# An LSTM on one core: bias first on the load queue, x products spread over the last 56 steps, later x behind Wh

**Profile.** One profiled execution on the slowest core, in us unless ns is written; L12 is line 12 of the kernel. 1 busy time (PEld: TensorE's weight loads), 2 busy tenths in 40 slices (PEclk: granted clock), 3 DMA queues, 4 the chain that ended last, 5 costly groups with the idle time before them and its releaser, 6 DMA issues.

```text
span 708.2 us, 28913 instructions
## 1 busy us (share of the span) xinstructions
PE 687.1 (97%) x12096; PEld 365.3 (52%) x12096; DVE 418.2 (59%) x1830; ACT 253.2 (36%) x818; POOL 1.6 (0%) x8
## 2 busy tenths in 40 slices
PE   6999999999999999999999999999999999999974
PEld 1334555555555555555555555555555555555531
DVE  4787566655655566565555556555565655656544
ACT  3466762333333233332323333233333323333211
POOL 0000000000000000000000000000000000000000
PEclk8999999999999999999999999999999999999987
DMA  9950000000000000000000000000000000000000
GB/s 333 411 233 17 11 17 18 10 18 18 10 16 15 15 7 15 15 7 15 15 13 9 15 15 7 15 15 7 15 15 15 7 15 15 7 15 15 17 10 16
DMA packets 13046, 26.05 MB, mean 37 GB/s; under 512 B 1488, under 2 KB 9808, under 8 KB 11984
## 3 DMA queue, kind: packets, MB, share of 16 engines
q1 hardware_dynamic: 12816, 25.24, 9.6%
q10 hardware_dynamic: 192, 0.26, 0.1%
HBM read 17.10 MB, written 8.39 MB: 36 GB/s over the span
## 4 chain that ended last, share of the span: by engine, by line
PE 97%; DVE 1%; DMA 1%; ACT 0%; ACTq 0%; issue 0%; DVEq 0%
PE z L162 97%; DMA bias_raw<-in_bias 1%; ACT ifo L245 0%; DVE c L382 0%; DVE hT_hi L405 0%; DVE c L375 0%; DVE cT L385 0%; ACTq L239 0%; DVE ig L378 0%; DVE oT L387 0%; ACT z L255 0%; DVE hT_lo L411 0%; DVE hT L407 0%; DVEq L43 0%; DVEq L404 0%
## 5 line engine op out<-in xcount | busy, mean ns | idle before, releaser
L375 DVE TENSOR_TENSOR c<-ifo,c 128x128 f32<-128x128 f32 x128 | 37.5, 293 | 250.8 <-ACT ifo L245 250.8
L245 ACT ACTIVATE ifo<-z 128x256 f32<-128x256 f32 x128 | 49.3, 385 | 341.5 <-PE z L162 341.5
L162 PE MATMUL z<-wh_hi,hT_hi 128*32 128x512 f16 x1936 | 127.8, 381 | 9.0 <-DVE hT_hi L405 9.0
L162 PE MATMUL z<-wh_lo,hT_hi 128*32 128x512 f16 x1936 | 129.1, 384 | 0.0
L162 PE MATMUL z<-wh_hi,hT_lo 128*32 128x512 f16 x1936 | 128.9, 383 | 0.0
L162 PE MATMUL z<-wx_hi,x_hi 128*32 128x512 f16 x1936 | 127.0, 379 | 0.0
L162 PE MATMUL z<-wx_hi,x_lo 128*32 128x512 f16 x1936 | 127.0, 379 | 0.0
L162 PE MATMUL z<-wx_lo,x_hi 128*32 128x512 f16 x1936 | 127.0, 379 | 0.0
L162 PEld LDWEIGHTS z<-wh_hi,hT_hi 128*32 128x32 f16 x1936 | 57.3, 97 | 58.0 <-DVE hT_hi L405 13.1
L252 ACT ACTIVATE tanhcT<-cT 128x64 f32<-128x64 f32 x256 | 51.5, 248 | 94.0 <-DVE cT L385 94.0
L162 PEld LDWEIGHTS z<-wh_hi,hT_lo 128*32 128x32 f16 x1936 | 58.7, 98 | 48.0 <-issue 2.7
(11 more groups left out here) (48 smaller groups left out, 358.3 us busy)
## 6 DMA issues: line engine op xcount, KB each, us to landing
x_all<-in_xT SPq DMA_DIRECT2D x16, 512.0 KB, 18.2
out_y<-y SPq DMA_DIRECT2D x64, 128.0 KB, 1.7
wx<-in_wx SPq DMA_DIRECT2D x4, 1024.0 KB, 11.1
wh<-in_wh SPq DMA_DIRECT2D x4, 1024.0 KB, 18.9
bias_raw<-in_bias ACTq DMA_DIRECT2D x4, 64.0 KB, 6.4
hT<-in_h0T SPq DMA_DIRECT2D x1, 64.0 KB, 13.3
```

Of the source, the lines that this page charges most:

```text
L162: mm = pe.matmul(z[u][j * B:(j + 1) * B, :], stationary[:, cols + kc * B:cols + (kc + 1) * B], moving[:, kc * W + j * G:kc * W + (j + 1) * ...
L245: nc.scalar.activation(ifo[:, 0:2 * HS], z[u][:, 0:2 * HS], ACT.Sigmoid, scale=unscale).then_inc(if_ready, 1)
L375: nc.vector.tensor_tensor(c[:, :], ifo[:, HS:2 * HS], c[:, :], ALU.mult).then_inc(fc_ready, 1)
```

**Timings so far.**

| what | value |
|---|---|
| time, median of 3 (lowest to highest) | 710.57 us (710.54 to 710.63) |
| profiled execution: its time, its span | 710.01 us, 708.2 us |
| PE busy | 687.1 us, 97% of the span |
| DVE, ACT busy | 418.2 us (59%), 253.2 us (36%) |
| chain that ended last | PE z L162 97%, DMA bias_raw<-in_bias 1% |
| first products with x | start at 10.29 us |
| granted PE clock, 6 to 12 and 12 to 20 us | 0.74, 0.77 |
| granted PE clock, 20 to 680 us | 1.00 |
| granted PE clock, 680 to 690, 690 to 700, 700 to 708.2 us | 0.74, 0.84, 0.71 |

**Computes.**

```python
xz = jnp.einsum('ntd,dk->ntk', x, Wx) + b      # x 32 x 128 x 512, Wx 512 x 2048
def step(carry, xz_t):
    prev_h, prev_c = carry
    ai, af, ao, ag = jnp.split(xz_t + prev_h @ Wh, 4, axis=1)
    i, f, o, g = sigmoid(ai), sigmoid(af), sigmoid(ao), tanh(ag)
    next_c = f * prev_c + i * g
    next_h = o * jnp.tanh(next_c)
    return (next_h, next_c), next_h
_, hs = jax.lax.scan(step, (h0, c0), swapaxes(xz, 0, 1))   # 128 steps, c0 = 0
return x + jnp.swapaxes(hs, 0, 1)
```

**Change tried.** The bias is laid out for all 128 partitions on the host and loaded by SP, as its first DMA. The x of steps 0 to 4 is the second; then come Wx, h0, Wh and the x of steps 5 to 7. SP then waits until the last piece of Wh has landed, and issues the x of steps 8 and on. The last of the eight PSUM banks is opened by 13 rounds of four matmuls with zeros instead of one. ScalarE's mean over the first eight steps of x moves from before the splits of Wh into step 0. The last seven blocks of eight steps leave TensorE's loop and are unrolled; in each of the steps 79 to 126 eleven x products follow the h products instead of twelve, so that the lead of x falls from five steps to one.

```diff
+    XU = 3 * KC
+    SPREAD = (AHEAD - 1) * XU
+    TAIL = 7 * U
+    OPEN = 13
...
-            load_x(0)
+            sp.dma_start(bias_raw[:, :], bias).then_inc(bias_loaded, 16)
+            sp.dma_start(x_all[:, 0:AHEAD * XC], xT[:, 0:AHEAD, :]).then_inc(x_first, 16)
             for n in range(2):
                 for kc in range(KC):
                     sp.dma_start(w32[n][:, kc * W:(kc + 1) * W], (wx, wh)[n][:, kc, :]).then_inc(w_loaded[n][kc], 16)
                 if n == 0:
                     sp.dma_start(hT[:, :], h0T).then_inc(h0_loaded, 16)
+            sp.dma_start(x_all[:, AHEAD * XC:XM * XC], xT[:, AHEAD:XM, :]).then_inc(x_loaded[0], 16)
+
+            sp.wait_ge(w_loaded[1][KC - 1], 16)
             for n in range(1, NX):
                 load_x(n)
...
-            def x_part(t, u):
-                pe.wait_ge(seeded, t + 1)
-                pe.wait_ge(xs_lo, split_count(t))
-                product(u, x_hi, w_hi[0], u * XC, False)
-                product(u, x_hi, w_lo[0], u * XC, False)
-                product(u, x_lo, w_hi[0], u * XC, False)
+            def x_part(t, u, first=0, count=XU):
+                if first == 0:
+                    pe.wait_ge(seeded, t + 1)
+                    pe.wait_ge(xs_lo, split_count(t))
+                for i in range(first, first + count):
+                    if i < KC:
+                        product_kc(u, x_hi, w_hi[0], u * XC, i, False)
+                    elif i < 2 * KC:
+                        product_kc(u, x_hi, w_lo[0], u * XC, i - KC, False)
+                    else:
+                        product_kc(u, x_lo, w_hi[0], u * XC, i - 2 * KC, False)
...
             for i in range(U):
-                for j in range(NS):
-                    mm = pe.matmul(z[i][j * B:(j + 1) * B, :], zeros[:, 0:B], zeros[:, 0:G], start=True, stop=True)
+
+                for k in range(OPEN if i == U - 1 else 1):
+                    for j in range(NS):
+                        mm = pe.matmul(z[i][j * B:(j + 1) * B, :], zeros[:, 0:B], zeros[:, 0:G], start=True, stop=True)
                 mm.then_inc(opened, 1)
-            pe.wait_ge(x_loaded[0], 16)
+            pe.wait_ge(x_first, 16)
...
                     mm.then_inc(z_done, 1)
+                    pe.wait_ge(x_loaded[0], 16)
...
-            with pe.Fori(NA // U, NI - 1) as it:
+            with pe.Fori(NA // U, NI - TAIL // U) as it:
                 for u in range(U):
                     h_part(it * U + u, u)
                     x_part(it * U + u + AHEAD, (u + AHEAD) % U)
-            for u in range(U):
-                h_part(T - U + u, u)
-                if u + AHEAD < U:
-                    x_part(T - U + u + AHEAD, u + AHEAD)
+
+            done = XU * (T - TAIL + AHEAD)
+            for t in range(T - TAIL, T):
+                h_part(t, t % U)
+                for i in range(XU if t < T - 1 - SPREAD else XU - 1):
+                    if done < XU * T:
+                        x_part(done // XU, done // XU % U, done % XU, 1)
+                        done += 1
...
-            for j in range(NS):
-                act.dma_start(bias_raw[j * B:(j + 1) * B, :], bias[j, :].partition_broadcast(B)).then_inc(bias_loaded, 16)
...
-            act.wait_ge(bias_loaded, 16 * NS)
+            act.wait_ge(bias_loaded, 16)
...
-            x_mean(0)
...
                 if t == 0:
-                    for n in range(1, NXA):
+                    for n in range(NXA):
                         x_mean(n)
...
-        "bias": np.asarray(L0_cond_b).reshape(4, NS, HS).transpose(1, 0, 2).reshape(NS, 4 * HS),
+        "bias": np.broadcast_to(bias, (NS, B, 4 * HS)).reshape(P, 4 * HS),
```

More of the change, by code:

```diff
@@ L18, in lstm_residual_kernel @@
     P, T, XC = xT.shape
-    NS, G = bias.shape
+    G = bias.shape[1]
+    NS = 4
     B = P // NS
@@ L88, in lstm_residual_kernel @@
         w_loaded = [[sem(f"w{n}_loaded{kc}") for kc in range(KC)] for n in "xh"]
+        x_first = sem("x_first")
         x_loaded = [sem(f"x_loaded{n}") for n in range(NX)]
@@ L257, in x_mean @@
             def x_mean(n):
-                if n > 0:
+                if n == 0:
+                    act.wait_ge(x_first, 16)
+                else:
                     act.wait_ge(x_magn_ready, n)
@@ L488 @@
               for w in (L0_cond_Wx, L0_cond_Wh))
+    bias = np.asarray(L0_cond_b).reshape(4, NS, HS).transpose(1, 0, 2).reshape(NS, 1, 4 * HS)
     arrays = {
```

**Estimate beforehand.** The prediction took TensorE as the limit in the steady part and a 5.02 us chain floor in the last 48 steps. From 710.6 us it took 11.6 for the end and 4.1 for the start: 694.9 us, range 692.2 to 697.6.

**Effect.** Run time went down by 2.6%.

The kernel after takes 692.0 us (median of four, 691.5 to 694.6) against 710.6 us before: the ratio is 0.9741, 95% interval 0.9713 to 0.9769. The profiled execution took 692.41 us with a span of 690.6 us. Where the 17.6 us between the two spans lie is read from ScalarE's first gate of each step: at step 0 the kernel after is 3.7 us ahead (30.15 against 33.84 us), at step 79 still 3.7 us (446.51 against 450.20), at step 127 it is 17.6 us ahead. So the start gives 3.7 us, the end 13.9 us and the steps between nothing.

The account below looks back on a forecast made before the run.

Parts of the forecast that it names:

- Bare last steps as the thing to remove: End: the last four steps, with no x product left, stretch to 24.67 us; spreading x products over 48 steps covers them.
- A floor of 5.02 us, set by the chain, for each of the 48 steps: Last 48 steps: the chain gates, cell, transpose, h, next product allows no step under 5.02 us, 241.0 us in all.
- the forecast 11.6 us for the end: End: 48 steps at 5.02 us, 241.0 us, against 44 at 5.18 plus 24.67, 252.6 us: 11.6 us saved.
- 23 products at 4.96 us: Last 48 steps: with eleven x products instead of twelve, TensorE's 23 products alone would take 4.96 us a step.
- The start, 4.1 us forecast: Start: products with Wh begin near 25.9 us instead of 30.16, 4.3 us earlier, of which 4.1 is kept.
- The clock's part: Start: extra opening matmuls should have raised the clock, so five steps of x take 5 x 3.43 us at full clock.
- the landing of Wx's first piece: Start: with fewer bytes ahead of it, Wx's first piece lands at an estimated 8.7 us; before, it was there by 9.24.
- VectorE's work: Start: VectorE's splits of Wx leave little room, so 4.1 of the 4.3 us is kept.
- Holding back later x: Loads at the start: keeping later x until Wh is in should be nearly free, as transfers seem to land in order already.
- Small gaps that bring the clock down: Last 48 steps: the floor's gaps lower the clock, 48 steps cost 322 us, about 776 us total; slower given 0.03.

**Why the prediction was right in its direction and too high.**

The main cause of the outcome is the end of the kernel. Spread over 48 steps, the x products cover the last four steps, which were bare: the gates of step 79 and of step 127 lie 238.7 us apart instead of 252.6, 13.9 of the 17.6 us. With the new start alone, and the end as before, the kernel took 705.8 us instead of 692.0.

**Bare last steps as the thing to remove: right.** They took 24.67 us for four before, against 5.02 us for one at the full clock, so by estimate 4.6 us of it was low clock and the rest was the chain with no x product beside it. After, each of the last four takes 5.02 us, and the granted clock stays at 1.00 from 9 to 685 us.

**A floor of 5.02 us, set by the chain, for each of the 48 steps: the step that failed.** The forecast put the chain from gate to next gate above TensorE's 23 products at 4.96 us. It read the 5.02 us from a single step of the last eight, which are unrolled on VectorE, and carried it to 41 steps that run in VectorE's loop. There the steps take 4.96 us, and TensorE sets the pace. The chain is shorter in the loop because the addition to c itself waits for i*g and starts 0.27 us after that product; in unrolled code an extra instruction waits for i*g ahead of it, and it starts after 0.32 us. 41 steps x 0.056 us is 2.3 us, which turns the forecast 11.6 us for the end into the measured 13.9. Two runs show it: with VectorE unrolled over the same steps nearly all take 5.02 us and the kernel 694.6 us; with the second wait moved to an earlier instruction they are back at 4.96 and the kernel at 692.4 us. The trace of the kernel before held the 0.27 us in every step of its loop.

The forecast was 2.9 us too high. Of this the floor is 2.3 us, and the start goes the other way by 0.4 us. The other 1.0 us is the distance of the traced executions from the medians: 710.0 against 710.6 us before, 692.4 against 692.0 after.

**23 products at 4.96 us: right, and the limit in the loop.** There the first h product starts 0.21 us after the last x product, the distance of any two products, so TensorE doesn't pause; in the steps of 5.02 us it starts 0.27 us after. But the loop's chain is close behind: the h weights are there only about 0.01 us before their product starts. From step 11 to step 79 a step of 24 products takes 5.18 us, 0.2158 us for each. The Trainium skill's page "TensorE: Matmul & The Clock Gate", section "Wait — 56ns, not 53.3ns?", gives 215.7 ns from start to start of two matmuls of 512 columns at the full clock; the trace agrees, with those 0.2158 us for four side by side.

**The start, 4.1 us forecast, 3.7 measured.** The clock's part came as computed: 2.7 us less for the first five steps of x. But the extra opening matmuls hold the clock rather than raise it: in the kernel before it was 1.00 from 5.6 to 8.9 us, and fell to 0.50 from 9 to 15.7 us after TensorE had been idle from 5.05 us on. The wait for the bias gave 1.0 us. What was off is the landing of Wx's first piece, forecast at 8.7 us because fewer bytes lie ahead of it: it was used at 9.28, and at 8.5 to 9.9 us in the five other kernels with the same first DMAs, so it differs from run to run by more than the 0.5 us that the fewer bytes were to give. VectorE's work did not stand in the way: its cell of step 0 started late, at 31.17 us, a full microsecond after the first gate, but its h was there at 33.04 and TensorE needed it at 33.31. With one round of opening matmuls instead of 13 the x products took 18.80 us, 1.6 us longer. But they took 18.86 us in one execution with all 13 rounds too, where Wx came at 9.8 us and the clock was 0.50 from 11 to 14 us. So the gain depends on when Wx comes, and how it divides between the opening and the earlier bias is not shown.

**Holding back later x: nearly free, right.** With the later x issued at once, without waiting for Wh, the kernel took 692.4 us, and the last piece of Wh landed no later.

**Small gaps that bring the clock down: it didn't happen.** TensorE's weight loads wait for h in the spread steps, 0.31 us each in the loop and 0.37 in the last seven, but its products go on meanwhile: they pause not at all in the loop, and for about 0.05 us a step in the last seven. The clock stays at 1.00.

**What to carry to other kernels.**

Work that is done ahead leaves the end bare; letting the lead shrink slowly over many steps hides that work under waits that are there anyway, as long as a step keeps just enough of it to cover the chain. Before a chain's length is carried from one stretch to another, see that both stretches are the same code: the loop and its unrolled end can differ in the waits on one instruction, and a few hundredths of a microsecond count where 41 steps stand in a row. Where two limits lie this close, a wait saved on the chain pays only down to the other limit: here from 5.02 to 4.96 us in the unrolled steps.

**What the runs showed of the hardware.**

Where a VectorE addition waited for two results in unrolled code, it started 0.04 to 0.05 us later than with one wait, though f*c had been there well before. In the trace an EVENT_SEMAPHORE of 0.021 us stands ahead of it and takes the wait for i*g, the result that comes last. With the wait for f*c put on an earlier instruction, this extra instruction was gone and the steps went from 5.02 to 4.96 us. The Trainium skill's page "Perfetto Trace Analysis", section "Identifying Dependency Chains", says that instructions waiting on multiple engines may get EventSemaphore instructions with additional wait conditions ahead of them. The trace agrees, with 32 of them in the 32 unrolled steps of the kernel after, though here both waits are on results of VectorE itself.

Times spread more where the end is bare: kernels with one ran from 700.3 to 708.5 us (ten executions) and from 706.8 to 712.4 us, kernels without one, with four executions each, within 1.1 to 3.7 us. The same bare step can take either time: step 126 took 5.02 us before and 6.69 us where only the start was changed.
